# Squares of one width, folded sums, moved warm-up products and an image loaded from two queues, in a two-layer attention and mixing kernel

### What does this kernel compute?

```python
def _gn(v, G=32, eps=1e-5):                     # mean and variance over groups of 8 channels
    ...
def _L0_conv_ref(x, qkv_w, conv_w, conv_b, gamma, beta):
    qkv = jnp.einsum('oc,bchw->bohw', qkv_w, x).reshape(B, 3, HEADS, DIM_HEAD, N)
    q = jax.nn.softmax(q, axis=-2) * scale
    k = jax.nn.softmax(k, axis=-1)
    v = v / N
    context = jnp.einsum('bhdn,bhen->bhde', k, v)
    out = jnp.einsum('bhde,bhen->bhdn', context, q)
    y = jnp.einsum('oc,bchw->bohw', conv_w, out) + conv_b[None, :, None, None]
    ...                                          # y normalised over the image, gamma, beta
def _L1_conv_ref(x, w_conv, w_se1, w_se_out):
    pooled = jnp.mean(x, axis=(2, 3))
    hid = jax.nn.silu(pooled @ w_se1.T)
    adapt = (hid @ w_se_out.T).reshape(B, O, C)
    w_b = w_conv[None, :, :, 0, 0] + adapt
    out = jnp.einsum('bihw,boi->bohw', x, w_b)
...
x = x + _L0_conv_ref(_gn(x), ...)                # x is (8, 256, 128, 128) float32
x = x + _L1_conv_ref(_gn(x), ...)
```

### What does the change do?

It does five things.

- The squares are 1024 wide for every pair, each half with a scratch tile of its own in `wide`; there are 32 of them. The one remaining `mix_high` on ScalarE per two pairs comes after the first square of an even pair, and the load of one piece of the weights (`load_se(0, 2)`) waits for an earlier event.
- DVE adds the columns of squares of the first 14 pairs into one (`SQS`); TensorE sums that one and the last two pairs' columns.
- Warm-up products: 3 ahead of the summed squares (2 before), 5 after (2), 4 after the hidden layer (1); in the load, 9 begin at the landing of piece 16 where 10 began at that of piece 18.
- The odd pieces of the image are loaded from ScalarE's queue.
- The last chunk's second half of output channels is computed, added and stored in two parts of 256 pixels, in a PSUM bank of its own for the last part.

```diff
+        sq_all = convT[:, 4:4 + NH * PAIRS].rearrange("p (n h) -> p h n", h=NH)
...
-        scratch = work[:, 4 * T:6 * T].bitcast(BF16).rearrange("p (c n) -> p c n", c=4)
-        scratch_last = [wide[:, h * T:(h + 1) * T].bitcast(BF16).rearrange("p (c n) -> p c n", c=2) for h in range(NH)]
+        scratch = [wide[:, h * T:(h + 1) * T].bitcast(BF16).rearrange("p (c n) -> p c n", c=2) for h in range(NH)]
...
+        def final(n, o, cols):
+            return (PS[:, 3, :] if cols.start else ring[n % 2 * NH + o])[:, cols]
...
+        LAST = ((0, slice(0, T)), (1, slice(0, T // 2)), (1, slice(T // 2, T)))
...
             for n, (c, size) in enumerate(pieces):
-                sp.dma_start(x_sb[:, c:c + size, :, :].rearrange("p c h n -> p c (h n)"),
-                             x[c:c + size].rearrange("c p h n -> p c (h n)")).then_inc(x_in[n], 16)
+                if n % 2 == 0:
+                    sp.dma_start(x_sb[:, c:c + size, :, :].rearrange("p c h n -> p c (h n)"),
+                                 x[c:c + size].rearrange("c p h n -> p c (h n)")).then_inc(x_in[n], 16)
...
-            for low_of, h, k in ((11, 0, 3), (12, 1, 3), (13, 0, 0), (14, 0, 1), (15, 1, 2)):
+            for low_of, h, k in ((11, 0, 3), (12, 1, 3), (12, 0, 2), (13, 0, 0), (14, 0, 1), (15, 1, 2)):
                 sp.wait_ge(mixl_ready, low_of + 1 + LOWS - PAIRS)
                 load_se(h, k)
-            sp.wait_ge(sq_done, NH * WIDE)
-            load_se(0, 2)
...
         def _(act):
+            for n, (c, size) in enumerate(pieces):
+                if n % 2 == 1:
+                    act.dma_start(x_sb[:, c:c + size, :, :].rearrange("p c h n -> p c (h n)"),
+                                  x[c:c + size].rearrange("c p h n -> p c (h n)")).then_inc(x_in[n], 16)
...
             def squares(n, h):
-                pairs = (2 * n, 2) if n < WIDE else (WIDE + n, 1)
-                act.wait_ge(ring_used, NH * (sum(pairs) - 1) + h + 1)
-                earlier = NH * n + h - (n > WIDE)
-                if earlier >= 1:
-                    act.wait_ge(sq_done, earlier)
-                sc.activation(scratch if pairs[1] == 2 else scratch_last[h], x_sb[:, 2 * pairs[0]:2 * sum(pairs), h, :], ACT.Square,
+                act.wait_ge(ring_used, NH * n + h + 1)
+                if n >= 1:
+                    act.wait_ge(sq_done, NH * (n - 1) + h + 1)
+                sc.activation(scratch[h], x_sb[:, 2 * n:2 * n + 2, h, :], ACT.Square,
                               scale=float(N) ** -0.5, bias=NB[:, h:h + 1], accum_out=sq_cols[n][:, h:h + 1]).then_inc(sq_done, 1)
             mix_high(2)
-            mix_high(4)
-            for u in range(2):
-                act.wait_ge(q_st[u], 16 * (NCH // 2))
-            for n in range(SQUARES):
+            for n in range(PAIRS):
                 squares(n, 0)
-                if 2 * n + 6 < PAIRS:
-                    mix_high(2 * n + 6)
+                if n % 2 == 0 and n + 4 < PAIRS:
+                    mix_high(n + 4)
                 squares(n, 1)
...
-            pe.wait_ge(x_in[-1], 16)
-            warm(10)
+            pe.wait_ge(x_in[-3], 16)
+            warm(9)
...
-            for n in range(SQUARES):
-                if n == SQUARES - 1:
-                    pe.wait_ge(vec1_ready, 1)
-                    mm(ps_gvar1, group[:, :], DEVSQ, start=False, stop=False)
-                    pe.wait_ge(ring_used, MIXED)
-                    warm(2, ring[3])
+            pe.wait_ge(vec1_ready, 1)
+            mm(ps_gvar1, group[:, :], DEVSQ, start=False, stop=False)
+            warm(3, ring[3])
+            pe.wait_ge(sqs_ready, 1)
+            mm(ps_gvar1, group[:, :], SQS, start=False, stop=False)
+            for n in range(PAIRS - 2, PAIRS):
                 pe.wait_ge(sq_done, NH * (n + 1))
-                ins = mm(ps_gvar1, group[:, :], sq_cols[n], start=False, stop=(n == SQUARES - 1))
+                ins = mm(ps_gvar1, group[:, :], sq_cols[n], start=False, stop=(n == PAIRS - 1))
             ins.then_inc(gvar1_ps, 1)
-            warm(2, ring[3])
+            warm(5, ring[3])
...
             ins.then_inc(hidden_ps, 1)
-            warm(1, ring[3])
+            warm(4, ring[3])
...
                 if n == NCH - 1:
-                    order.sort(key=lambda ho: ho[1])
+                    order = [(h, o, cols) for o, cols in LAST for h in range(NH)]
...
+            dve.wait_ge(sq_done, NH * (PAIRS - 2))
+            v_.tensor_reduce(SQS, sq_all[:, :, 0:PAIRS - 2], axis=AXX, op=ALU.add).then_inc(sqs_ready, 1)
```

More of the change, by code:

```diff
@@ L216, in block_program @@
         ring_full, ring_used, sq_done = sem("ring_full"), sem("ring_used"), sem("sq_done")
-        mean1_ready, gmean1_ps, var1_ready, gvar1_ps, gvar1_ready, dev1_ready, vec1_ready = (
-            sem(n) for n in ("mean1_ready", "gmean1_ps", "var1_ready", "gvar1_ps", "gvar1_ready", "dev1_ready", "vec1_ready"))
+        mean1_ready, gmean1_ps, var1_ready, gvar1_ps, gvar1_ready, dev1_ready, vec1_ready, sqs_ready = (
+            sem(n) for n in ("mean1_ready", "gmean1_ps", "var1_ready", "gvar1_ps", "gvar1_ready", "dev1_ready", "vec1_ready", "sqs_ready"))
         se1r_ready, hidden_ps, hidden_exp, weights_ready = (sem(n) for n in ("se1r_ready", "hidden_ps", "hidden_exp", "weights_ready"))
@@ L227, in block_program @@
         MIXED = NH * PAIRS
+        LAST = ((0, slice(0, T)), (1, slice(0, T // 2)), (1, slice(T // 2, T)))
         LOWS = PAIRS + 1
-        WIDE = 5
-        SQUARES = PAIRS - WIDE
         block = ctx.enter_context(nc.Block())
@@ L332, in _ @@
                 else:
[L333 to L336, removed]
+                    for k, (h, cols) in enumerate(LAST):
+                        sp.wait_ge(ring_used, MIXED + NH * n + k + 1)
+                        sp.dma_start(out[n, :, h, cols], x_sb[:, n, h, cols]).then_inc(stored, 16)
+            sp.wait_ge(stored, 16 * (NCH - 1 + len(LAST)))
         @block.gpsimd
@@ L853, in _ @@
                     pe.wait_ge(ring_used, MIXED + NH * (n - 2) + o + 1)
-                order = [(h, o) for h in range(NH) for o in range(NH)]
+                order = [(h, o, slice(0, T)) for h in range(NH) for o in range(NH)]
                 if n == NCH - 1:
-                    order.sort(key=lambda ho: ho[1])
-                for h, o in order:
+                    order = [(h, o, cols) for o, cols in LAST for h in range(NH)]
+                for h, o, cols in order:
                     if n == 0:
@@ L866, in _ @@
                     for m, (a, b) in enumerate(PARTS):
-                        last = mm(ring[n % 2 * NH + o], WS[:, a, h, o * P:(o + 1) * P], parts[:, b, h, :],
+                        last = mm(final(n, o, cols), WS[:, a, h, o * P:(o + 1) * P], parts[:, b, h, cols],
                                   start=(h == 0 and m == 0), stop=(h == NH - 1 and m == len(PARTS) - 1))
@@ L1096, in _ @@
                     dve.drain()
-                for o in range(NH):
-                    dve.wait_ge(ring_full, MIXED + NH * n + o + 1)
-                    v_.scalar_tensor_tensor(x_sb[:, n, o, :], ring[n % 2 * NH + o], DD[:, o:o + 1], x_sb[:, n, o, :],
+                for k, (o, cols) in enumerate(LAST if n == NCH - 1 else [(o, slice(0, T)) for o in range(NH)]):
+                    dve.wait_ge(ring_full, MIXED + NH * n + k + 1)
+                    v_.scalar_tensor_tensor(x_sb[:, n, o, cols], final(n, o, cols), DD[:, o:o + 1], x_sb[:, n, o, cols],
                                             ALU.add, ALU.add).then_inc(ring_used, 1)
```

### What did one profiled run look like?

How to read it: one execution, slowest core, us unless ns; L and a number is a source line. 1 busy time by engine, 2 the same in 40 slices (tenths; PEclk the granted TensorE clock), 3 DMA queues, 4 the chain that set the end, 5 groups by cost and what they waited for, 6 DMA issues and landing times.

```text
span 422.3 us, 6123 instructions; the slowest of 8 cores (418.2 to 422.3 us)
## 1 busy us (share of the span) xinstructions
PE 357.3 (85%) x2066; PEld 305.4 (72%) x2066; DVE 317.6 (75%) x529; ACT 272.0 (64%) x462; POOL 272.0 (64%) x192
## 2 busy tenths in 40 slices
PE   0000059999999999999999999999998999999996
PEld 0000058798999889988998898777785788888885
DVE  3687575888888888888888885788880477777775
ACT  1200425899999999999999988278894244444441
POOL 2400002698988898989888987999993244444441
PEclk9999999999999999999999999999996899999999
DMA  7999957233443344434443346776660054444545
GB/s 187 327 326 334 334 192 214 77 105 126 146 149 128 111 137 150 139 109 127 151 144 111 121 149 179 239 260 203 185 200 6 31 215 185 188 185 190 202 198 201
DMA packets 24783, 73.56 MB, mean 174 GB/s; under 512 B 2608, under 2 KB 2736, under 8 KB 24496
## 3 DMA queue, kind: packets, MB, share of 16 engines
q1 hardware_dynamic: 24752, 73.17, 51.9%
HBM read 47.99 MB, written 26.21 MB: 176 GB/s over the span
## 4 chain that ended last, share of the span: by engine, by line
PE 76%; SPq 9%; DMA 5%; ACT 3%; issue 3%; POOL 2%; DVE 1%; DVEq 0%; ACTq 0%; POOLq 0%
PE PS L867 21%; PE PS L666 20%; SPq L250 9%; PE PS L789 8%; PE PS L684 6%; DMA x_sb<-x 5%; PE PS L714 3%; PE PS L723 3%; PE PS L715 3%; PE PS L716 3%; PE PS L704 3%; PE PS L643 2%; PE PS L845 2%; ACT wide L598 1%; POOL qhl L401 1%
## 5 line engine op out<-in xcount | busy, mean ns | idle before, releaser
L666 PE MATMUL PS<-xhl,wqk 128*128 128x512 f32 x384 | 104.7, 408 | 0.1
L867 PE MATMUL PS<-xhl,e_hl 128*128 128x512 f32 x372 | 84.6, 389 | 0.0
L867 PEld LDWEIGHTS PS<-xhl,e_hl 128*128 128x128 f32 x372 | 69.8, 188 | 14.4
L388 POOL TENSOR_TENSOR xt_hl<-xt,xt_hl 128x1024 fp32r<-128x1024 f32 x32 | 70.5, 2203 | 8.9 <-ACT xt_hl L525 8.9
L666 PEld LDWEIGHTS PS<-xhl,wqk 128*128 128x128 f32 x384 | 67.6, 189 | 11.7 <-issue 0.3
L458 POOL TENSOR_TENSOR xhl<-x_sb,xhl 128x512 fp32r<-128x512 f32 x32 | 41.4, 1296 | 50.7 <-ACT xhl L621 48.4
L396 POOL TENSOR_TENSOR work<-work,bn 128x512 f32<-128x512 f32 x32 | 58.5, 1827 | 19.9 <-DVE bn L982 19.9
L621 ACT ACTIVATE xhl<-x_sb 128x512 fp32r<-128x512 f32 x62 | 38.9, 631 | 45.2 <-PE PS L867 45.2
L1099 DVE SCALAR_TENSOR_TENSOR x_sb<-PS,sm,x_sb 128x512 f32<-128x512 f32 x64 | 45.9, 751 | 21.1 <-PE PS L867 21.0
L904 DVE BATCH_NORM_STATS2 bn<-x_sb 128x6 f32<-128x512 f32 x56 | 35.1, 682 | 17.2 <-DMA x_sb<-x 17.2
L646 PE MATMUL PS<-sm,group 128*128 128x2 f32 x2 | 0.6, 350 | 55.5 <-DVE sm L913 55.5
(11 more groups left out here) (198 smaller groups left out, 737.5 us busy)
## 6 DMA issues: line engine op xcount, KB each, us to landing
xt<-x_tok SPq DMA_DIRECT2D x32, 512.0 KB, 3.7
x<-x_sb SPq DMA_DIRECT2D x31, 512.0 KB, 2.6
x_sb<-x SPq DMA_DIRECT2D x12, 1024.0 KB, 22.9
q_dram<-work SPq DMA_DIRECT2D x32, 256.0 KB, 2.2
work<-q_dram SPq DMA_DIRECT2D x9, 512.0 KB, 4.8
x_sb<-x SPq DMA_DIRECT2D x7, 512.0 KB, 20.6
xt<-q_dram SPq DMA_DIRECT2D x7, 512.0 KB, 4.1
work<-se_w SPq DMA_DIRECT2D x4, 512.0 KB, 5.4
```

The lines of the kernel that those rows point to most:

```text
L388: gp.tensor_tensor(xt_hl[:, :, S1C:S1C + C], xt_v[:, g % 2, :, :], xt_hl[:, :, 0:C].bitcast(F32), ALU.subtract).then_inc(xtl_ready, 1)
L666: last = mm(dst, wqk[:, a, h, w * HID:(w + 1) * HID], xhl[:, g % 2, b, h, :], start=(n == 0), stop=(n == len(PARTS) * NH - 1))
L867: last = mm(ring[n % 2 * NH + o], WS[:, a, h, o * P:(o + 1) * P], parts[:, b, h, :], start=(h == 0 and m == 0), stop=(h == NH - 1 and m == ...
```

### How long did it take before?

| what | us |
|---|---|
| median of 3 runs (lowest to highest) | 422.59 (421.88 to 422.71) |
| the profiled execution | 423.98 |
| its span on the slowest core, core 7 | 422.3 |
| spans of the other cores | 418.2 to 420.0 |
| TensorE busy | 357.3 (85%) |
| DVE busy | 317.6 (75%) |
| ScalarE busy, GpSimd busy | 272.0 each (64%) |
| image load, first issue to last landing | 0.8 to about 58 |
| mixing loop, first product of the chain to last square | 267.9 to 320.2 |
| last loop on the chain | 330.8 to 419.0 |

### What happened to the run time?

Change in run time: -0.35%.

The changed kernel takes 421.12 us (median of 17 executions), the kernel before 422.46 us beside it: a ratio of 0.9965, 95% interval 0.9953 to 0.9976, so 1.5 us faster. Executions in which the cores of one die or of both ran at a lower granted clock (one of each kernel here, 463.37 and 450.08 us, and most of those of the experiments' kernels) took over 11 us longer and are left out of every ratio and comparison of times: where a kernel has no other execution, its total is not used, and only stretches at an undisturbed clock are compared.

A forecast was written before the change was run, and what follows sets the result against it. The prediction took three places of the chain to change, the loops between staying as they are: middle 4.8 us, start 0.9, end 0.5, sum 6.2, to 416.4; it took 417.0, as part of the clock's share may fail, range 414.6 to 420.6.

The forecast's parts named there:

- The middle: Between the mixing's last addition and the last loop: 2.0 us from squares, 2.9 and 0.5 from the clock, less 0.6; 4.8 us.
- squares 1024 wide follow the additions: Middle: ScalarE keeps up with DVE, last square ends near 317.3 instead of 320.16, so TensorE's sum comes 2.0 us earlier.
- the longer warm-ups hold TensorE's clock: Middle: 12 warm-up products for 5 keep the clock from falling to 0.50; 2.9 us more, and 0.5 on the hidden products.
- The forecast's 2.9 us for these products: Middle, second layer's 64 products: 6.39 us before, 3.5 expected as 16 steps at the full-clock pitch of 0.21.
- the squares and small products, put at 1.9: Middle: 2.0 us from the earlier sum, 0.5 on the hidden products, less 0.6 for warm-ups that outlast their waits.
- The load: Image load at the start: DMA engines already full, so the second queue was given nothing.
- The moved warm-up: Start: warm-up ran to 62.87 though DVE had the statistics at 61.46; begun two pieces earlier it ends in time, 0.9 us.
- The end: After the last loop: the last addition of 0.75 us halves and the last store halves, 0.5 us.
- The way to a slower kernel: Last pieces 2 us late, TensorE idle before the first products, clock falling in the middle: about 424; chance of slower 0.05.

### Why was the prediction wrong in size?

The changed kernel is 1.5 us faster (421.12 us beside 422.46, ratio 0.9965, interval 0.9953 to 0.9976); the forecast was 5.6 us faster, 417.0 with a range of 414.6 to 420.6. The main cause of the outcome: the change gives 4.9 us between the mixing loop and the last one, and loses 2.75 us before the first loop, mostly because the image, loaded from two queues, lands out of the order in which VectorE takes its statistics: VectorE's last step on them begins 3.13 us after the image is there, where it was 1.24.

**The middle, forecast 4.8 us, measured 4.9: right in sum, with terms shifted.** The forecast had squares 1024 wide follow the additions and end about 1.3 us after the last one. They do: 1.28 us after it on every core, where it was 4.1, and from the last addition to the 64 products of the second layer's weights it is 5.37 us, where it was 8.33. And it had the longer warm-ups hold TensorE's clock: the granted clock stays at 1.00 through the small products, where it had fallen to 0.50 (from 2.4 to 1.2 GHz), and the 64 products take 3.66 us in place of 6.39. The forecast's 2.9 us for these products (its 16 steps of 0.21 make 3.4 us and not the 3.5 written) was read on the slowest core, where TensorE was at 0.50 for nearly all of them; the others took 4.7 to 5.9 us before, so up to the constant's products it gave 1.93 us on the mean core, and the squares and small products, put at 1.9, gave 2.96. With the squares and sums of the change but the old, fewer warm-ups the clock fell again, after TensorE had been busy for 0.50 us in each of two microseconds, and that way took 8.72 us in place of 6.46 (four cores). The Trainium skill, "TensorE: Matmul & The Clock Gate", section "What's actually happening", says that the slow state is the default and that activity lifts it; the trace agrees, with 1.00 where 12 warm-up products stood and 0.50 where 5 did.

**The load, forecast 0, measured 2.3 us lost: the step that failed.** The prediction said that the load keeps the DMA engines full already, "so I give the second queue nothing". The first half is right: from 30 to 50 us the DMA share was 1.01 with one queue and is 0.99 with two, and the image landed at 58.00 us before and 58.42 after. The second half does not follow. The second queue did not bring the last bytes sooner, but it changed which bytes came first. VectorE takes the 32 chunks in a fixed order. With one queue it had chunk 27 done, and began the first aggregation, 5.6 us ahead of the last landing (means 52.37 and 58.00), and the last aggregation began 1.24 us after that landing. The first aggregation needs chunks 0 to 27. With one queue chunks 26 and 27 landed at 50.0 and 51.6; with two queues chunk 27, from ScalarE's queue, landed at 51.2, ahead of its turn, and chunk 26, from SP's, only at 53.7, and the first aggregation began only 3.4 us ahead of the last landing (55.05 and 58.42). From the landing of the later of these two chunks to the last aggregation it is 7.7 us before and 7.9 after, so that work now stood out by 1.9 us more; the last aggregation began 3.13 us after the last landing. With the whole image loaded from one queue again, and all else of the change kept, it was 1.25 us and the kernel took 417.5 us (one execution) against 421.8 for the kernel before on that chip. With the second queue kept for half of the twelve 1 MB pieces, and the last seven pieces in one queue, it was 1.26 us and the kernel took 417.9 and 418.2 us. The two queues put alone into the kernel before gave 2.88 us. The Trainium skill, "DMA: Bandwidth & Descriptors", section "Issuing engines are not separate DMA queues", says that transfers issued from different engines run on the same 16 DMA engines and interleave; the runs agree, and show what the interleaving does to a consumer in fixed order. From the fourth piece on, each piece from ScalarE's queue landed 1.0 to 3.2 us ahead of SP's piece that came before it in turn (means); why that queue ran ahead is open.

**The moved warm-up, forecast 0.9 us gained, measured 0.84 gained and 1.1 or more lost.** TensorE's small product that sums the statistics over the groups no longer waits for warm-up products: it begins 0.77 us after VectorE's last aggregation in place of 1.61. But nine warm-up products, begun two pieces earlier, then 0.83 us idle, left TensorE slow on six of eight cores: the way from there to the first projection is 4.54 us on the mean, 4.7 to 5.1 on those six, where it was 3.44, and two of them lost 0.8 and 1.1 us more from the first projection to the first queries. With eleven products in that place it was 3.50, with the old ten in the old place (and one queue) 3.45. With this step and the second queue both taken back, single cores took 413.1 us on the mean, against 418.4 for the kernel before on that chip: 5.3 us, close to the 5.6 forecast for the whole change. The prediction had named this idle time only in its way to a slower kernel; it belonged in the sum, since the same rule, a clock that follows what TensorE did before, was what the middle's gain rested on.

**The end, forecast 0.5 us, measured 0.1.** The last addition is halved, 0.75 to 0.48 us, but from its end to the end of the span it is 2.69 us in place of 2.50 (means), so the smaller last store brought nothing. In the five other kernels with the halved store this was 2.47 to 2.68 us, in the one other with the whole store 2.62.

**The way to a slower kernel** that the prediction gave, 424 us: the last pieces landing late by 2 us, TensorE idle before the first products, and the clock falling in the middle. The statistics were late by 1.9 us, but not because the end of the image was, which came only 0.4 us later: it was chunk 26, ahead of the end, that landed 3.7 us late. That the size fits is in part luck. The first products were slow, as it said. The clock did not fall in the middle, and so the time ended between that and the forecast. The forecast of "faster" holds; the time lies 0.5 us above the range.

What stays open: the sixteen executions of the changed kernel in the ratio spread over 2.9 us (419.44 to 422.33), those of the kernel before over 1.0. Whether TensorE is slow or fast at the start of the slowest core could explain much of it, with 1.3 to 2.8 us at stake up to the first queries, but this was not tried: no set of comparable times was taken with eleven warm-up products. Whether those eleven hold because they are more work or because they leave less idle time is open too.

### What carries over to other kernels?

Where a load already fills the DMA engines, as here, a second queue can reorder it without bringing its end sooner: before splitting, look at who takes the pieces and in what order, and keep the last pieces, behind which the consumer's work is exposed, in one queue in that order. Warm-up products are worth their time where TensorE would otherwise work in short pieces between waits, but whether they are enough differs from core to core: count the slowest core, and price a gain on waiting against the slow products it may bring. A gain that is certain by the trace at one place (here 4.9 us) says nothing of a small side change made with it.

### What did the runs show of the hardware that was not expected?

- TensorE's pace in the load's products changes by 1.84 times between cores of one execution (12 records of 128 columns in 2.91 us or 1.58), while the granted clock's column says 1.00 for both:

```profile
66.00:68.00 2.00, 2.00 (x10) 2.00 (x11) 0.70 (x3) 0.97 (x4) 0.73 (x1) 1.00 1.12 281
```

That is core 6 of the changed kernel, windows, in the slow products. Ahead of the first rise the records' own lengths tell the pace, and that column doesn't; where TensorE had become fast and fell back, it did show the fall (0.50 on core 4 with nine warm-up products and one queue).

- A fall of the granted clock came without a long idle time: with the old number of warm-up products in the middle and no idle time above 0.9 us on core 0, TensorE busy 0.50 us in each of two microseconds, it was at 0.59 in the second and at 0.50 behind it.
- With eleven warm-up products in the load, the 22 records took on four cores 4.04 to 4.24 and 4.59 us, and on the other four 5.04, with the same instructions: the pace rises at a different point of the work from core to core.
- A last store of half the size took no less time from the last addition to the end (2.69 against 2.50 us).
- Pieces of one load taken in turn from SP's and ScalarE's queue landed out of turn: chunk 27 at 51.2 us and chunk 26 at 53.7 (means of the cores), where one queue gave 51.6 and 50.0.
